# Gated cross-attention with a LoRA feed-forward on 8 cores: new order tables around the gate and the last scores, context loaded first, x of batch 1 loaded sooner, two rests of o on VectorE

## The chip, the cores and the metric

The kernel runs on the 8 cores of one Trainium2 chip. The batch of 16 is divided, 2 per core; the cores don't talk to each other. The metric is the device time of the slowest core, in microseconds (us); lower is better. The engines are named as in the profile: PE is TensorE, ACT is ScalarE, DVE is VectorE, POOL is GpSimd, and SP is SyncE, which here only issues the DMAs.

## What is computed

For each batch of 256 tokens of width 256 (16 heads of 64, 8 experts of rank 4, feed-forward width 1024), in float32:

```python
x = x + tanh(g_xattn) * (softmax(clip(mask(q @ k.T / 8), -5, 5)) @ v @ Wo + bo)
#   q = layernorm(x) @ Wq;  k, v = split(context @ Wkv)
h = layernorm(x)
e = argmax(h @ gate_W.T + gate_b)                  # one expert per token
inter = relu(h @ wi_W.T + wi_b + (h @ lora_A[e].T) @ lora_B[e].T)
x = x + tanh(g_ffn) * (inter @ wo_W.T + wo_b)
```

## The kernel before

Each float32 operand of a matmul is held as a pair: `hi`, rounded to the fast format fp32r, and `lo`, the rest. A product is three passes: hi*hi, lo*hi and hi*lo. So each result of PE is rounded by ACT (out of PSUM, "hi") and then its rest is taken by DVE (PSUM minus hi) or by POOL (SBUF minus hi; POOL takes the rests of what lies in SBUF). Weights come by DMA, ACT rounds a piece ("hi:wq 0.0" in the tables), DVE or POOL takes its rest ("lo:wq 0.0").

A step is written `name batch.part`. In each batch: `ctx` (the context rounded), `x_stats`, `x_rstd`, `x_norm` (layernorm on DVE, POOL, DVE), `xT` (PE transposes x), `q`, `k` (four groups, 12 matmuls each), `v` (four parts, 6 matmuls each), then 8 pairs of heads: `scores` (24 matmuls of half height, of which the trace shows 12), `clip` (DVE), `probs` (ACT takes exp twice, once rounded; POOL takes the rest), `apply` (probs times v, 12 matmuls, the third four of them with the rest of probs), `den` (ACT copies the denominators out of PSUM), `norm` (five DVE instructions divide o). `o` rounds two pairs of o (ACT) and takes their rest (POOL). Then `wo`, `x2`, `x2_stats`, `x2_rstd`, `x2_norm`, `x2T`, `gate` (PE), `choose` (DVE picks the expert), `downT` (PE), `up` and `add_lora` (four parts), `y`, store. `fill` is two 128x128 matmuls on constants whose result nobody reads; eleven more such matmuls open the program. `bounds` turns the mask into limits for `clip` (two tiny DVE instructions). Work of batch 0's feed-forward is laid between the attention of batch 1.

Each engine runs its steps in the order of a table written out by hand (TENSOR_ORDER, SCALAR_ORDER, VECTOR_ORDER, GPSIMD_ORDER, SYNC_ORDER, lines 15 to 59); semaphores tie the engines together. An engine that waits for one step holds up all that stand behind it. q, k, v, xT, gate, downT, up and y share two PSUM banks in turn (`g_ps`), so PE waits before such a step until the rest (`lo`) of the step two turns back has been taken:

```python
before = [u for u in TENSOR[:at] if set(banks_taken(u)) & set(mine)]
if before:
    wait(pe, FREES[before[-1][0]], *before[-1][1:])
```

`scores` uses two other banks by turns (freed by `clip`), `apply` two more (freed by `norm`). `x 1.0` on SP waits until PE has transposed x of batch 0, and all loads behind it in SP's table wait too. L498 is the rest of probs, L813 x_norm and x2_norm, L911 bounds, L920 clip, L795 any rest on DVE, L468 the rest of a weight on POOL, L629 fill, L614 the transposes of x, L685 q, L766 up.

Of the kernel before, what the change touches and what calls it, by code (L numbers as in the profile page):

```python
# [13 lines left out]

TENSOR_ORDER = (
# [9 lines left out]

SCALAR_ORDER = (
# [9 lines left out]

VECTOR_ORDER = (
# [10 lines left out]

GPSIMD_ORDER = (
# [5 lines left out]

SYNC_ORDER = (
# [3 lines left out]


def in_order(text):
# [993 lines left out]
```

## Time and profile before

| | us |
|---|---|
| time, median of 3 runs | 133.84 (133.01 to 142.21) |
| profiled execution, its time | 134.72 |
| profiled execution, span of its slowest core (6) | 132.9 |
| spans of the other seven cores | 129.9 to 130.9 |
| PE busy | 122.7 (92% of the span) |
| DVE busy | 96.2 (72%) |
| ACT busy | 84.2 (63%) |
| POOL busy | 81.5 (61%) |
| DMA | 9.39 MB, nearly all weights loaded in the first 24 us and around 36 us and 63 us |

The span is from the first to the last instruction of a core; the time holds 1.8 us more that lie around it. The page is that of core 6. The granted clock of PE is 1.00 in all its slices.

### The profile page before, as it was taken

To read this page: it belongs to the slowest core of one execution; us is meant where nothing else is said; L and a number is where in the kernel's file an instruction comes from. 1 tells how busy PE (TensorE), PEld (TensorE's weight loads), DVE (VectorE), ACT (ScalarE), POOL (GpSimd) and SP (SyncE) were. 2 spreads that over 40 slices of the span, in tenths; PEclk is the share of its full clock that TensorE was granted. 3 is DMA by queue.
4 is the path that set the end of the run, shared out by engine and by line. 5 is a ranking of instruction groups with operands and counts; after the bars stand their busy time and mean duration, and the time that the engine had idled before them with its cause. 6 is when DMAs were issued, how large, how long until landed. Compare 5 with 4: busy or idle time off the path is not lost.

```text
span 132.9 us, 2671 instructions; the slowest of 8 cores (129.9 to 132.9 us)
## 1 busy us (share of the span) xinstructions
PE 122.7 (92%) x1002; PEld 113.9 (86%) x1002; DVE 96.2 (72%) x207; ACT 84.2 (63%) x132; POOL 81.5 (61%) x67
## 2 busy tenths in 40 slices
PE   5986699999999999999999999887998998999992
PEld 5974668798989999898999999677997998999991
DVE  0062799796889999999989998999888258260621
ACT  3332867899993999999979948649987300101600
POOL 4630294959799489992999975976987553100000
PEclk9999999999999999999999999999999999999999
DMA  3999996000191000000706000000000000110011
GB/s 105 193 292 308 324 306 220 7 0 0 9 353 41 2 5 0 0 0 5 219 20 237 5 0 0 0 0 5 2 0 0 0 5 0 39 39 5 0 39 39
DMA packets 4332, 9.39 MB, mean 71 GB/s; under 512 B 608, under 2 KB 1120, under 8 KB 4320
## 3 DMA queue, kind: packets, MB, share of 16 engines
q1 hardware_dynamic: 4320, 9.22, 22.0%
q8 instruction: 8, 0.13, 0.4%
q14 instruction: 4, 0.03, 0.1%
HBM read 8.70 MB, written 0.52 MB: 69 GB/s over the span
## 4 chain that ended last, share of the span: by engine, by line
PE 48%; DVE 17%; POOL 11%; DMA 8%; ACT 6%; issue 6%; SPq 2%; DVEq 0%; POOLq 0%
PE o_ps L668 10%; DMA w_buf<-in_Wv 8%; PE g_ps L786 7%; PE g_ps L685 5%; POOL probs_lo_part L498 5%; PE s_ps L647 5%; PE s_ps L729 4%; PE g_ps L714 4%; PE s_ps L766 4%; PE g_ps L700 4%; DVE exp_s L920 3%; POOL oT_lo L474 2%; DVE bound L911 2%; POOL wi_lo L468 2%; ACT probs_hi_part L537 2%
## 5 line engine op out<-in xcount | busy, mean ns | idle before, releaser
L498 POOL TENSOR_TENSOR probs_lo_part<-exp_s,probs_hi_part 128x1024 fp32r<-128x1024 f32 x16 | 39.3, 2456 | 10.9 <-ACT exp_s L538 10.8
L920 DVE SCALAR_TENSOR_TENSOR exp_s<-s_ps,bound 128x1024 f32<-128x1024 f32 x16 | 19.5, 1217 | 2.2 <-PE s_ps L647 1.6
L537 ACT ACTIVATE probs_hi_part<-exp_s 128x1024 fp32r<-128x1024 f32 x16 | 16.9, 1056 | 1.0 <-DVE exp_s L920 0.9
L538 ACT ACTIVATE exp_s<-exp_s 128x1024 f32<-128x1024 f32 x16 | 16.7, 1045 | 0.0
L474 POOL TENSOR_TENSOR oT_lo<-o_raw,oT_hi 128x512 fp32r<-128x512 f32 x8 | 10.5, 1309 | 3.7 <-ACT oT_hi L522 3.7
L668 PE MATMUL o_ps<-probs_hi_part,v_hi 128*128 128x256 f32 x64 | 10.7, 289 | 0.2 <-issue 0.2
L668 PE MATMUL o_ps<-probs_lo_part,v_hi 128*128 128x256 f32 x64 | 10.7, 289 | 0.1
L668 PE MATMUL o_ps<-probs_hi_part,v_lo 128*128 128x256 f32 x64 | 10.2, 282 | 0.0
L668 PEld LDWEIGHTS o_ps<-probs_hi_part,v_hi 128*128 128x128 f32 x64 | 8.7, 188 | 1.0 <-issue 0.4
L668 PEld LDWEIGHTS o_ps<-probs_lo_part,v_hi 128*128 128x128 f32 x64 | 8.7, 191 | 0.8 <-POOL probs_lo_part L498 0.7
L522 ACT ACTIVATE oT_hi<-o_raw 128x512 fp32r<-128x512 f32 x8 | 5.0, 629 | 6.3 <-DVE o_raw L833 5.3
L668 PEld LDWEIGHTS o_ps<-probs_hi_part,v_lo 128*128 128x128 f32 x64 | 8.8, 190 | 0.0
L786 PE MATMUL g_ps<-wf_hi,inter_hi 128*128 128x256 f32 x32 | 8.0, 289 | 0.1
L468 POOL TENSOR_TENSOR wq_lo<-w_buf,wq_hi 128x512 fp32r<-128x512 f32 x2 | 3.6, 1798 | 7.0 <-ACT wq_hi L522 7.0
L786 PE MATMUL g_ps<-wf_lo,inter_hi 128*128 128x256 f32 x32 | 7.8, 283 | 0.0
L685 PE MATMUL g_ps<-xT_hi,wq_hi 128*128 128x256 f32 x32 | 5.4, 290 | 2.6 <-DVE xT_lo L795 2.3
L825 DVE STREAM_TRANSPOSE den_T<-o_raw 128x256 f32<-128x256 f32 x16 | 7.0, 438 | 0.9 <-ACT o_raw L545 0.6
L685 PEld LDWEIGHTS g_ps<-xT_hi,wq_hi 128*128 128x128 f32 x32 | 4.4, 188 | 3.7 <-DVE xT_lo L795 2.5
L829 DVE STREAM_TRANSPOSE o_raw<-den_inv 128x256 f32<-128x256 f32 x16 | 7.1, 446 | 0.6
L799 DVE BATCH_NORM_STATS2 stats<-x_in 128x6 f32<-128x256 f32 x6 | 2.4, 421 | 6.9 <-DMA x_in<-in_x 6.8
L647 PE MATMUL s_ps<-qT_hi,kT_hi 64*128 64x256 f32 x64 | 7.4, 308 | 0.0
L544 ACT ACTIVATE o_raw<-o_ps 64x256 f32<-64x256 f32 x16 | 6.1, 381 | 1.8 <-PE o_ps L668 1.5
(165 smaller groups left out, 356.5 us busy)
## 6 DMA issues: line engine op xcount, KB each, us to landing
w_buf<-in_Wk SPq DMA_DIRECT2D x4, 256.0 KB, 8.2
w_buf<-in_Wq SPq DMA_DIRECT2D x4, 256.0 KB, 10.4
w_buf<-in_Wv SPq DMA_DIRECT2D x2, 512.0 KB, 10.5
w_buf<-in_Wo SPq DMA_DIRECT2D x2, 512.0 KB, 11.9
w_buf<-in_wiT SPq DMA_DIRECT2D x2, 512.0 KB, 4.3
w_buf<-in_woT SPq DMA_DIRECT2D x2, 512.0 KB, 4.8
x_in<-in_x SPq DMA_DIRECT2D x3, 256.0 KB, 5.1
c_in<-in_ctxT SPq DMA_DIRECT2D x2, 256.0 KB, 7.6
```

The source lines that it names most:

```text
L468: pool.tensor_tensor(w[1], buf, as_f32(w[0]), ALU.subtract).then_inc(split[name][k], 1)
L474: pool.tensor_tensor(oT[1][:, 2 * k:2 * k + 2, :], o_raw[:, s:s + 2, :], as_f32(oT[0][:, 2 * k:2 * k + 2, :]), ALU.subtract).then_inc(o_lo ...
L498: pool.tensor_tensor(lo, exp_s[:, k % 2, heads, :, :], as_f32(hi), ALU.subtract) \
L537: act.activation(probs[0][:, k % 2, :, :, :], c, ACT.Exp, scale=SCALE).then_inc(exp_hi, 1)
L538: act.activation(c, c, ACT.Exp, scale=SCALE).then_inc(exp_done, 1)
L647: last = pe.matmul(s_ps[a][:, h, j, :], kT[kp][rows, slot, a, keys], qT[qp][rows, slot, a, :], start=j == 0 and n == 0, stop=j == JC - 1 a ...
L668: last = pe.matmul(o_ps[k % 2][:, h, :], v[vp][:, j, k, h:h + 2, :].rearrange("k a d -> k (a d)"), probs[pp][:, k % 2, h, j, :], start=n = ...
L685: last = pe.matmul(ps[:, T * a:T * a + T], wq[wp][:, c, cols], xT[xp][:, c, :], start=n == a == c == 0, stop=n == 2 and a == 1 and c == KC ...
L786: last = pe.matmul(ps[:, 0:D], inter[ip][:, f, 128 * k:128 * k + 128], wf[wp][:, f, :], start=n == f == wp == 0, stop=n == 1 and f == FC - 1)
L825: dve.transpose(den_T[:, :], o_raw[:, slot, :]).then_inc(den_turned, 1)
L829: dve.transpose(o_raw[:, slot, :].rearrange("p (a b) -> p a b", b=32), den_inv[:, :, None].to_broadcast([128, T // 32, 32])).then_inc(inv_ ...
L920: last = dve.scalar_tensor_tensor(exp_s[:, k % 2, :, :, :].rearrange("p h j t -> p (h j) t"), s_ps[k % 2][:, :, :, :].rearrange("p h j t - ...
```

## The change

Only the five tables change; two names in them are new for their engine: `ctx 0.0`, `o 0.2` and `o 1.2` in VECTOR_ORDER take rests that POOL took, and `hi:gate 0.0` goes from DVE to ACT. Of the diff two lines, PE's first:

```diff
-    "fill 0.172, k 0.0, fill 0.173, xT 0.0, k 0.1, q 0.0, v 0.0, scores 0.0, v 0.1, q 0.1, scores 0.1, v 0.2, "
+    "fill 0.219, fill 0.221, k 0.0, fill 0.223, fill 0.208, fill 0.222, xT 0.0, k 0.1, q 0.0, v 0.0, scores 0.0, "
```

In words, what moves besides what the rows below show. SP: before wk0, ctx, x, wk1, wq0, wv0, smalls, ...; now ctx, wk0, x, wq0, wk1, wv0, smalls, and x of batch 1 is the 11th load (was the 15th); wk2 and wk3 go back by several places. PE: scores 0.2 and 0.3 ahead of k 0.2 and v 0.3; scores 0.6 and 0.7 ahead of q 1.1; v 1.1 ahead of scores 1.0; k 1.2 ahead of scores 1.2; scores 1.5 behind x2T 0.0 (was ahead of apply 1.3); add_lora 0.1 behind apply 1.6; in the last up, downT comes after up 1.1 and two add_lora before up 1.3. ACT: the roundings of wi 0.0, wf 0.0 and wf 0.1 come sooner, x2T 0.0 ahead of probs 1.4, o 1.0 later. DVE: x2 0.0 ahead of norm 1.1, up 0.3 ahead of x2_stats 1.0.

At the start of PE's program, where g_ps of L700 is k, L629 the fills and L614 xT:

```order
 L622 MATMUL g_ps<-ident 128x128 x11
-L629 MATMUL o_ps<-ident 128x128 x2
-L700 MATMUL g_ps<-cT_hi,wk_hi 128x256 x4
-L700 MATMUL g_ps<-cT_lo,wk_hi 128x256 x4
-L700 MATMUL g_ps<-cT_hi,wk_lo 128x256 x4
-L629 MATMUL o_ps<-ident 128x128 x2
+L629 MATMUL o_ps<-ident 128x128 x4
+L700 MATMUL g_ps<-cT_hi,wk_hi 128x256 x4
+L700 MATMUL g_ps<-cT_lo,wk_hi 128x256 x4
+L700 MATMUL g_ps<-cT_hi,wk_lo 128x256 x4
+L629 MATMUL o_ps<-ident 128x128 x6
 L614 MATMUL g_ps<-ident,x_in 128x128 x4
```

Six more constant matmuls (twelve records in the trace, where each is two) stand ahead of xT 0.0.

On DVE in the first 25 us, from xT 0.0 to the first instructions of batch 1's statistics:

```order
 L795 TENSOR_TENSOR wq_lo<-w_buf,wq_hi 128x2x256
+L911 TENSOR_SCALAR bound<-rows_in 128x2x2 x2
 L795 TENSOR_TENSOR kT_lo<-g_ps,kT_hi 128x512
 L795 TENSOR_TENSOR wv_lo<-w_buf,wv_hi 128x2x512
 L795 TENSOR_TENSOR qT_lo<-g_ps,qT_hi 128x512
-L911 TENSOR_SCALAR bound<-rows_in 128x2x2 x2
 L795 TENSOR_TENSOR v_lo<-g_ps,v_hi 128x4x2x64
 L920 SCALAR_TENSOR_TENSOR exp_s<-s_ps,bound 128x1024
 L795 TENSOR_TENSOR v_lo<-g_ps,v_hi 128x4x2x64
 L795 TENSOR_TENSOR wv_lo<-w_buf,wv_hi 128x2x512
+L799 BN_STATS stats<-x_in 128x6
 L795 TENSOR_TENSOR qT_lo<-g_ps,qT_hi 128x512
-L799 BN_STATS stats<-x_in 128x6
 L920 SCALAR_TENSOR_TENSOR exp_s<-s_ps,bound 128x1024
+L795 TENSOR_TENSOR wo_lo<-w_buf,wo_hi 128x1024
 L795 TENSOR_TENSOR v_lo<-g_ps,v_hi 128x4x2x64
```

The two bounds instructions go three steps forward, and the rest of wo 0.0 comes straight behind clip 0.1.

On POOL in the last third of its program, from the rest of probs 1.3 on:

```order
 L498 TENSOR_TENSOR probs_lo_part<-exp_s,probs_hi_part 128x1024 x2
 L461 TENSOR_TENSOR rstd<-var_eps,neg_half 128x2
-L515 TENSOR_TENSOR x<-x,rows_in 128x512
+L474 TENSOR_TENSOR oT_lo<-o_raw,oT_hi 128x512
+L468 TENSOR_TENSOR wi_lo<-w_buf,wi_hi 128x2x512
+L498 TENSOR_TENSOR probs_lo_part<-exp_s,probs_hi_part 128x1024 x3
 L474 TENSOR_TENSOR oT_lo<-o_raw,oT_hi 128x512
 L498 TENSOR_TENSOR probs_lo_part<-exp_s,probs_hi_part 128x1024
-L468 TENSOR_TENSOR wi_lo<-w_buf,wi_hi 128x2x512
-L498 TENSOR_TENSOR probs_lo_part<-exp_s,probs_hi_part 128x1024
-L474 TENSOR_TENSOR oT_lo<-o_raw,oT_hi 128x512
-L498 TENSOR_TENSOR probs_lo_part<-exp_s,probs_hi_part 128x1024 x2
+L515 TENSOR_TENSOR x<-x,rows_in 128x512
+L468 TENSOR_TENSOR wf_lo<-w_buf,wf_hi 128x1024
```

The rest of wi 0.1 and of o 1.0 come before probs 1.4, the rest of o 1.1 now stands behind the rests of probs 1.5 and 1.6, and the bias of x2 (L515) goes behind probs 1.7.

## Rows read from the trace of the kernel before

**Rows 1.** The page: its head, and busy time of PE and DVE (share of the span).

```profile
span 132.9 us, 2671 instructions; the slowest of 8 cores (129.9 to 132.9 us)
...
PE 122.7 (92%) x1002; PEld 113.9 (86%) x1002; DVE 96.2 (72%) x207; ACT 84.2 (63%) x132; POOL 81.5 (61%) x67
```

**Rows 2.** Spans and granted clocks of three of the cores.

```profile
core 0: 130.9 us, clock 1.000
core 1: 129.9 us, clock 1.000
...
core 6: 132.9 us, clock 1.000
```

**Rows 3.** Timeline of PE, core 6: start, us, engine, instruction, [idle before, releaser].

```profile
8.54 0.61 PE L629 MATMUL o_ps<-ident 128*128 128x128 f32 x4
9.70 0.66 PE L614 MATMUL g_ps<-ident,x_in 128*128 128x128 f32 x4 [0.56 <-DVE x_in L813]
...
14.31 0.74 PE L685 MATMUL g_ps<-xT_hi,wq_hi 128*128 128x256 f32 x4 [2.33 <-DVE xT_lo L795]
...
24.73 0.74 PE L685 MATMUL g_ps<-xT_hi,wq_hi 128*128 128x256 f32 x4 [0.31 <-DVE qT_lo L795]
```

**Rows 4.** The same of core 0, its transposes of x.

```profile
10.31 0.66 PE L614 MATMUL g_ps<-ident,x_in 128*128 128x128 f32 x4 [1.47 <-DVE x_in L813]
```

**Rows 5.** Timeline of ACT, core 6: the fifth load, rounded as it lands.

```profile
12.42 0.63 ACT L522 ACTIVATE wq_hi<-w_buf 128x512 fp32r<-128x512 f32 x1 [3.09 <-DMA w_buf<-in_Wq]
```

**Rows 6.** Timeline of DVE and POOL, core 6, first 21 us.

```profile
4.55 1.27 POOL L468 TENSOR_TENSOR wk_lo<-w_buf,wk_hi 128x512 fp32r<-128x512 f32 x1 [2.16 <-ACT wk_hi L522]
...
15.86 1.21 DVE L795 TENSOR_TENSOR wv_lo<-w_buf,wv_hi 128x1024 fp32r<-128x1024 f32 x1
15.91 2.31 POOL L468 TENSOR_TENSOR wq_lo<-w_buf,wq_hi 128x512 fp32r<-128x512 f32 x1 [7.04 <-ACT wq_hi L522]
...
17.60 2.57 DVE L911 TENSOR_SCALAR bound<-rows_in 128x4 f32<-128x4 uint8 x2
...
19.17 0.96 POOL L492 MEMSET v_lo<- 128x1024 f32 x1
```

**Rows 7.** Timeline of DVE and POOL, core 6, 23 to 33 us.

```profile
23.54 2.41 POOL L498 TENSOR_TENSOR probs_lo_part<-exp_s,probs_hi_part 128x1024 fp32r<-128x1024 f32 x1 [2.17 <-ACT exp_s L538]
...
23.98 0.69 DVE L795 TENSOR_TENSOR qT_lo<-g_ps,qT_hi 128x512 fp32r<-128x512 f32 x1 [0.83 <-ACT qT_hi L522]
...
28.42 0.74 DVE L813 TENSOR_SCALAR x_in<-x_in,moments,rstd 128x256 f32<-128x256 f32 x2 [0.23 <-POOL rstd L461]
...
29.18 1.22 DVE L795 TENSOR_TENSOR wo_lo<-w_buf,wo_hi 128x1024 fp32r<-128x1024 f32 x1
...
29.52 3.15 POOL L498 TENSOR_TENSOR probs_lo_part<-exp_s,probs_hi_part 128x1024 fp32r<-128x1024 f32 x1 [1.13 <-ACT exp_s L538]
```

**Rows 8.** Busy time by stretch, core 6: length, PE, PEld, DVE, ACT, POOL, clock, DMA.

```profile
50.00:66.00 16.00, 16.00 (x141) 14.61 (x140) 15.32 (x28) 15.69 (x25) 13.14 (x7) 1.00 0.13 36
```

**Rows 9.** Timeline of core 6, 79 to 91 us, around the gate.

```profile
79.98 1.23 DVE L920 SCALAR_TENSOR_TENSOR exp_s<-s_ps,bound 128x1024 f32<-128x1024 f32 x1 [0.42 <-PE s_ps L647]
81.12 0.72 DVE L813 TENSOR_SCALAR x2n<-x,moments,rstd 128x256 f32<-128x256 f32 x2
...
83.84 0.69 DVE L795 TENSOR_TENSOR x2T_lo<-g_ps,x2T_hi 128x512 fp32r<-128x512 f32 x1
...
84.59 0.62 PE L744 MATMUL g_ps<-gate_w_hi,x2T_hi 128*128 128x40 f32 x4 [0.47 <-DVE x2T_lo L795]
...
90.58 0.41 PE L751 MATMUL g_ps<-ident,down_s 128*128 128x128 f32 x2 [1.23 <-DVE down_s L795]
```

**Rows 10.** Timeline of core 6, 93 to 102 us, the last pairs of batch 1.

```profile
93.30 1.30 POOL L474 TENSOR_TENSOR oT_lo<-o_raw,oT_hi 128x512 fp32r<-128x512 f32 x1
...
94.56 2.41 POOL L498 TENSOR_TENSOR probs_lo_part<-exp_s,probs_hi_part 128x1024 fp32r<-128x1024 f32 x1
...
97.03 0.75 PE L668 MATMUL o_ps<-probs_lo_part,v_hi 128*128 128x256 f32 x4
...
98.61 0.45 DVE L825 STREAM_TRANSPOSE den_T<-o_raw 128x256 f32<-128x256 f32 x1 [0.37 <-ACT o_raw L545]
...
101.44 0.74 PE L766 MATMUL g_ps<-x2T_hi,wi_hi 128*128 128x256 f32 x4 [0.41 <-DVE inter_lo L983]
```

66 rows, old and new, of tables (GPSIMD_ORDER, SCALAR_ORDER, SYNC_ORDER, TENSOR_ORDER) are left out of this document.

## The prediction, made before the changed kernel ran

> **What bounds the kernel now.** I read the page first: PE is busy 122.7 us of 132.9, DVE 96.2 [rows 1]. Reordering removes no work, so it can only win back PE's idle time, 132.9 - 122.7 = 10.2 us, part of it fixed (the start, before the constants are there, and the last store). The timeline of PE shows what is left. After q 0.0 at 14.31 PE is nearly gapless to the end; the gaps with a name are 0.31 before q 0.2 [rows 3], 0.47 before gate and 1.23 before downT [rows 9], 0.41 before up 0.3 [rows 10], and about as much again hides in stretched groups. Before 14.31 lie 0.56 ahead of xT and 2.33 ahead of q 0.0 [rows 3]. So nothing the tables do can be worth more than some 5 us, and 2% is 2.7.
>
> The list of cores comes next: core 6 has 132.9, cores 0 and 1 have 130.9 and 129.9 at the same clock [rows 2]. Core 6 is late because its fifth load (Wq, piece 0) landed at 12.42 and ACT stood 3.09 us for it with xT behind it [rows 5]. The ordinary cores follow when x is normed: core 0 starts xT at 10.31, after 1.47 idle [rows 4]. The time is the slowest core's, so these two kinds of core both count.
>
> My working is against the profiled execution: 134.72 us, of which 132.9 is core 6's span and 1.8 lie around it. The median of the runs shown is 133.84, 0.9 lower; I apply the difference to that.
>
> **The start.** PE gets six more fill matmuls, twelve records. Four take 0.61 us, of which some 0.14 is the last one draining, so twelve are 3 x 0.47 = 1.4. Before, the fills ended at 8.54 + 0.61 = 9.15 and xT began at 9.70 [rows 3]; now they end near 10.55. Where x was ready sooner this is a pure loss of 0.85. Core 0, whose x is ready only at 10.31, loses almost nothing. That ctx is loaded first and its rest goes to DVE frees POOL, but the fills stand ahead of k 0.0 too, so nothing comes of it.
>
> Against it stands bounds. Two instructions on 128x4 values took 2.57 us on DVE [rows 6], because they waited: the first for POOL's wq_lo (15.91 + 2.31 = 18.22), the second for the memsets of the ones (19.17 + 0.96 = 20.13). Moved before kT_lo they meet an idle POOL (its next instruction needs the rounding of Wq piece 1, later than this), and the 0.3 us I allow fits where DVE waits for kT_hi anyway. The memsets meet no such DVE instruction later. So clip 0.0 is no longer held by DVE. Counted from the start T of q 0.0 the path to q 0.2 is then PE's own work: q 1.45, v 1.65 (its third pass waits for wv_lo), scores 0.75, v 1.45, a rounding 0.65, two exps 2.0, a rounding 0.6, a rest 0.7 and some 0.3 of hand-overs: T + 9.55, against 24.73 - 14.31 = 10.42 before [rows 3]. That is -0.9.
>
> An ordinary core: +0.65 to +0.85 (fills), -0.9: about -0.2. Core 0: -0.9. A core whose fifth load is late: that load is now Wk piece 1, three roundings ahead of xT's instead of two, so q 0.0 starts at 14.8 rather than 14.31, and the net is -0.4. I take **-0.5** for whatever core is slowest. Bounds of it: -0.9 (nothing is lost to the fills), and +1.4 (bounds costs its 2.57 again, now ahead of kT_lo).
>
> **From 25 to 43 us.** scores 0.2 and 0.3 come before k 0.2 and v 0.3. PE's work is the same and I find each operand there in time: clip 0.1 is done before scores 0.3, and the last to arrive for v 0.3 is its bank, freed by the rest of q 0.2, 0.4 us ahead. x of batch 1 lands early enough in either order (its load waits for xT on SP, and the loads issued before it are still under way then, so the queues don't run dry). DVE has one new risk here, priced below. **0** with it left out.
>
> **From 43 to 77 us.** DVE is busy 15.32 of 16.00 us and ACT 15.69 [rows 8]. The rest of o 0.2 puts 0.7 more on DVE (a rest of 128x512 takes 0.69, rows 7), ahead of clip 1.1, and everything DVE does after it slips by 0.6. ACT has lost a rounding of 1.05 us there (wi 0.0 comes sooner), which gives back about half. So x2 0.1 is some 0.2 late; but DVE then waited 0.42 for scores 1.4 [rows 9], so it is absorbed. **0**, at worst +0.6.
>
> **The gate.** x2T could start 0.8 earlier, since scores 1.5 no longer stands before it. But x2_norm (81.12 + 0.72) follows clip 1.4 in both kernels, and that one follows scores 1.4, which hasn't moved. PE then waits some 0.6 ahead of x2T, in place of the 0.47 ahead of the gate; the rest of x2T stays behind norm 1.2 on DVE (83.84), so gate starts at 84.6 as before, and choose, all DVE, lets downT go at 90.6 [rows 9]. **0**, -0.5 at best, +0.4 at worst: v 1.3's rest now comes after norm 1.3, and apply 1.4's second pass needs it.
>
> **The last pairs.** POOL took the rest of o 1.1 (1.30) between those of probs 1.5 and 1.6, so apply 1.6's third pass ran at 97.03 only, as 94.56 + 2.41 had ended [rows 10]. With o 1.1 behind probs 1.6, that rest is done about 96.05 and apply 1.6 isn't held; apply 1.5 isn't either, since wi 0.1's rest no longer sits before probs 1.5. Then den 1.6 and norm 1.6 come 0.6 earlier (98.61 to 97.95), and with them the rest of up 0.1, which up 0.3 waited for: 101.44 becomes 100.8. What is late next is the rest of probs 1.7, which now has o 1.1 before it: apply 1.7 waits 0.35 in a place where up 0.3 would wait anyway. **-0.65.** The rest of o 1.2 on DVE comes behind norm 1.7, 0.6 before wo needs it. The new order in the last up gives -0.05.
>
> **Sum:** -0.5 - 0.65 - 0.05 = -1.2. 134.72 becomes 133.5, and the median 133.84 becomes 132.7 (rounded up).
>
> **Rivals.**
> *The rest of wo 0.0 meets POOL.* It now comes straight behind clip 0.1, about 0.2 us before POOL ends the rest of probs 0.0 (qT_lo starts 0.44 after it, then 0.6 and 1.15 of DVE, against 2.41; rows 7), and POOL has wk_lo 0.2 ready behind it. The two can't run together: wk_lo took 1.27 alone, wq_lo 2.31 where it started just after wv_lo [rows 6], and probs_lo 3.15 just after wo_lo [rows 7]. Before, wo_lo came first. If POOL goes on, wo_lo starts 1.3 later, the rest of q 0.2 with it, and PE stands about 0.75 before v 0.3: 133.4. If DVE gets in between, wk_lo has 1 us to spare.
> The Trainium skill speaks against the change here: its page SBUF — State Buffer, "Who interferes with whom", says that a VectorE instruction with two inputs in SBUF shuts out a GpSimd instruction that reads SBUF and the other way round, for the whole instruction, whoever starts first. By that rule the stall is there wherever POOL's next one issues first. The trace agrees on the exclusion with the 2.31 against 1.27.
> *x_norm 1.0 behind the rest of probs 0.2: the slower side.* Like bounds, x_norm (L813, 0.74 for two) took its time beside an idle POOL [rows 7]. It now comes after norm 0.0, k 0.2 and v 0.3, and by my count ends only 0.3 us before POOL starts the rest of probs 0.2 (2.41). Past that point DVE stands for up to 2.4 us, with the rest of wq 0.3 and clip 0.3 behind it, and PE some 2.2 in q 0.3: 134.9.
> *The late core drops out.* If no core's fifth load is late in the changed kernel's runs, the slowest is like core 0: 130.9 - 0.9 - 0.7 + 1.8 = 131.1 to 131.5.
> *The tables just trade one wait for another,* as at the gate, and the last pairs too: -0.3, 133.5. It is the first rival's number.
>
> **How the numbers follow.** Forecast 45%, wo_lo against POOL or a traded wait 30%, x_norm 10%, the late core gone 12%, something larger and slower 3%. The range 131.4 to 134.7 leaves out part of the last three. Faster by over 2%, about what a measurement can tell from no change, is below 131.16: 8%. Slower by over 2% is above 136.5: 4%. The rest, 88%, is within.
>
> **What would show it.** In the changed kernel's profile: xT of an ordinary core at 10.3 to 10.6 with no wait before it; bounds under 0.5 us; q 0.2 about 0.2 earlier on ordinary cores; wo_lo on DVE starting within 0.3 us of clip 0.1's end; a wait of 0.6 ahead of x2T 0.0 and none ahead of gate; downT still released by down_s; no gap in apply 1.6, and up 0.3 about 10.2 behind downT (10.86 before). I am wrong if bounds is still slow, if PE has a gap of over 0.5 between 25 and 77 us, or if the choice on DVE ends sooner.

## The result, and the profile after

The changed kernel takes 131.81 us (median of 4 runs, 131.74 to 131.96), the kernel before 134.25 beside it (133.01 to 142.21). In some executions, whatever the kernel, the cores of a die run several per cent slower (142.21 is one), and all ratios leave these out. The ratio is 0.9855, with a 95% interval of 0.9806 to 0.9903: 1.45% shorter, inside the 2% that I called the same. Run a second time among the experiments, it is 131.66 against 133.21, ratio 0.9896 (0.9847 to 0.9945). I had forecast 132.7, range 131.4 to 134.7: in the range, but 0.9 too long.

**The page.** Its head and the busy times, as [rows 1]:

```profile
span 129.7 us, 2695 instructions; the slowest of 8 cores (129.0 to 129.8 us)
...
PE 122.2 (94%) x1014; PEld 114.5 (88%) x1014; DVE 96.6 (75%) x209; ACT 84.5 (65%) x133; POOL 77.0 (59%) x64
```

PE's work is the same (122.7 before, 12 records of fills among the new ones), the span is 3 us shorter, and what PE waits has gone from 10.2 us to 7.5. The cores, as [rows 2]:

```profile
core 0: 129.3 us, clock 0.998
...
core 3: 129.8 us, clock 1.000
```

There is no late core: 129.0 to 129.8, where before it was 129.9 to 132.9. So the two profiles differ by two things, what each core does sooner (1.0 us by the median core, 130.5 and 129.45) and the core that was 2 us behind the rest.

**The start.** Timelines of PE, DVE and POOL on core 3 (start, us, engine, instruction, [idle before, releaser]), which answer to [rows 3, 6, 7]:

```profile
6.38 1.33 PE L629 MATMUL o_ps<-ident 128*128 128x128 f32 x8
...
8.96 1.50 PE L629 MATMUL o_ps<-ident 128*128 128x128 f32 x12
10.68 0.66 PE L614 MATMUL g_ps<-ident,x_in 128*128 128x128 f32 x4 [0.22 <-DVE x_in L813]
12.78 0.70 PE L685 MATMUL g_ps<-xT_hi,wq_hi 128*128 128x256 f32 x4
...
22.52 0.74 PE L685 MATMUL g_ps<-xT_hi,wq_hi 128*128 128x256 f32 x4
...
13.21 0.23 DVE L911 TENSOR_SCALAR bound<-rows_in 128x4 f32<-128x4 uint8 x2
...
22.38 1.21 DVE L920 SCALAR_TENSOR_TENSOR exp_s<-s_ps,bound 128x1024 f32<-128x1024 f32 x1
23.51 1.31 DVE L795 TENSOR_TENSOR wo_lo<-w_buf,wo_hi 128x1024 fp32r<-128x1024 f32 x1
...
31.59 0.73 DVE L813 TENSOR_SCALAR x_in<-x_in,moments,rstd 128x256 f32<-128x256 f32 x2
...
21.33 2.41 POOL L498 TENSOR_TENSOR probs_lo_part<-exp_s,probs_hi_part 128x1024 fp32r<-128x1024 f32 x1 [1.08 <-ACT exp_s L538]
23.70 2.27 POOL L468 TENSOR_TENSOR wk_lo<-w_buf,wk_hi 128x512 fp32r<-128x512 f32 x1
...
32.88 2.39 POOL L498 TENSOR_TENSOR probs_lo_part<-exp_s,probs_hi_part 128x1024 fp32r<-128x1024 f32 x1 [2.06 <-ACT exp_s L538]
```

bounds takes 0.23 us instead of 2.57. xT still waits 0.22 for x, and 0.22 to 0.92 on six of the eight cores, where I had expected the fills to leave no wait. q 0.2 starts 9.74 behind q 0.0 (22.52 - 12.78) and no longer waits. The rest of wo 0.0 took 1.31 us, not the stalled 2.4; POOL's wk_lo, issued right behind its own probs_lo, paid instead (2.27, alone 1.27 in [rows 6]). x_norm 1.0 ended at 32.3, 0.56 us before POOL needed the port.

**The gate and the last pairs.** Core 3 again, timelines of PE, DVE, POOL and ACT, against [rows 9, 10]:

```profile
79.47 0.63 PE L614 MATMUL g_ps<-ident,x2n 128*128 128x128 f32 x4 [0.43 <-DVE x2n L813]
82.44 0.52 PE L744 MATMUL g_ps<-gate_w_hi,x2T_hi 128*128 128x40 f32 x4
...
87.98 0.41 PE L751 MATMUL g_ps<-ident,down_s 128*128 128x128 f32 x2 [0.82 <-DVE down_s L795]
...
97.16 0.74 PE L668 MATMUL o_ps<-probs_lo_part,v_hi 128*128 128x256 f32 x4 [0.25 <-POOL probs_lo_part L498]
...
98.48 0.74 PE L766 MATMUL g_ps<-x2T_hi,wi_hi 128*128 128x256 f32 x4 [0.35 <-DVE inter_lo L983]
...
91.08 2.41 POOL L498 TENSOR_TENSOR probs_lo_part<-exp_s,probs_hi_part 128x1024 fp32r<-128x1024 f32 x1 [0.88 <-ACT exp_s L538]
93.45 1.31 POOL L474 TENSOR_TENSOR oT_lo<-o_raw,oT_hi 128x512 fp32r<-128x512 f32 x1
94.71 2.40 POOL L498 TENSOR_TENSOR probs_lo_part<-exp_s,probs_hi_part 128x1024 fp32r<-128x1024 f32 x1
...
94.85 0.38 ACT L544 ACTIVATE o_raw<-o_ps 64x256 f32<-64x256 f32 x1 [0.23 <-POOL oT_lo L474]
```

The wait has moved from the gate to x2T (0.43), as forecast, and downT is still released by the choice. up 0.3 comes 10.50 behind downT; it was 10.86 in [rows 9, 10].

Cut into stretches by the first matmul of each, an ordinary core of before (core 0) and the core above compare like this (us; worked out from the two timelines of PE):

| stretch | before, core 0 | after, core 3 | difference | forecast |
|---|---|---|---|---|
| q 0.0 to apply 0.0 | 11.81 | 11.25 | -0.56 | -0.9 |
| apply 0.0 to xT 1.0 | 12.00 | 12.00 | 0 | 0 |
| xT 1.0 to wo 0.0 | 33.50 | 33.15 | -0.35 | 0 |
| wo 0.0 to downT | 18.90 | 18.80 | -0.10 | 0 |
| downT to up 0.3 | 10.84 | 10.50 | -0.34 | -0.65 |
| up 0.3 to up 1.0 | 15.74 | 15.80 | +0.06 | 0 |
| up 1.0 to y 1.0 | 7.10 | 6.88 | -0.22 | -0.05 |

The last row but one is +0.1 in the mean over the cores (15.83 against 15.73), so a third of what the last pairs gain is lost again behind up 0.3. And xT 0.0 starts at 10.31 us in the mean over the eight cores, 9.75 before. Two rows of this table are furthest from what I said: a gain of 0.35 where I had none, and half of the forecast one in the last pairs. The experiments are about those, about what made the start shorter, and about the late core.

### The profile page after: what moved, and what is told of

It reads as the page before. It is cut to its first block, busy times and chain, and to the rows that moved or that the text cites. A ratio compares the mean times of both kernels' runs of the same rounds, so it can differ in the third digit from the quotient of the medians.

```text
span 129.7 us, 2695 instructions; the slowest of 8 cores (129.0 to 129.8 us)
## 1 busy us (share of the span) xinstructions
PE 122.2 (94%) x1014; PEld 114.5 (88%) x1014; DVE 96.6 (75%) x209; ACT 84.5 (65%) x133; POOL 77.0 (59%) x64
## 4 chain that ended last, share of the span: by engine, by line
PE 71%; DVE 11%; POOL 6%; DMA 5%; issue 3%; ACT 2%; SPq 1%; ACTq 0%; DVEq 0%; POOLq 0%
PE o_ps L668 13%; PE g_ps L685 9%; PE s_ps L647 8%; PE g_ps L714 8%; PE g_ps L700 8%; PE g_ps L786 7%; PE s_ps L729 5%; DMA x_in<-in_x 5%; PE g_ps L729 4%; PE s_ps L766 4%; POOL probs_lo_part L498 4%; PE g_ps L614 1%; DVE exp_s L920 1%; PE g_ps L766 1%; POOL rstd L461 1%
## 5 line engine op out<-in xcount | busy, mean ns | idle before, releaser
L498 POOL TENSOR_TENSOR probs_lo_part<-exp_s,probs_hi_part 128x1024 fp32r<-128x1024 f32 x16 | 38.6, 2410 | 12.0 <-ACT exp_s L538 11.9
L474 POOL TENSOR_TENSOR oT_lo<-o_raw,oT_hi 128x512 fp32r<-128x512 f32 x6 | 7.8, 1304 | 3.6 <-ACT oT_hi L522 3.6
L522 ACT ACTIVATE xT_hi<-g_ps 128x512 fp32r<-128x512 f32 x3 | 1.8, 594 | 8.9 <-PE g_ps L614 8.9
L522 ACT ACTIVATE kT_hi<-g_ps 128x512 fp32r<-128x512 f32 x8 | 4.8, 595 | 4.1 <-PE g_ps L700 4.0
L832 DVE TENSOR_TENSOR o_raw<-o_ps,o_raw 64x256 f32<-64x256 f32 x16 | 6.7, 416 | 0.5
L833 DVE TENSOR_TENSOR o_raw<-o_ps,o_raw 64x256 f32<-64x256 f32 x16 | 6.8, 428 | 0.2
L461 POOL TENSOR_TENSOR rstd<-var_eps,neg_half 128x2 f32<-128x2 f32 x4 | 2.8, 698 | 7.0 <-DVE var_eps L808 7.0
```

The source lines that it names most:

```text
L474: pool.tensor_tensor(oT[1][:, 2 * k:2 * k + 2, :], o_raw[:, s:s + 2, :], as_f32(oT[0][:, 2 * k:2 * k + 2, :]), ALU.subtract).then_inc(o_lo ...
L498: pool.tensor_tensor(lo, exp_s[:, k % 2, heads, :, :], as_f32(hi), ALU.subtract) \
```

## The experiments

They ran in three groups, each beside the kernel before on the same chip. Its median was 133.57, 133.21 and 133.73 us there, so ratios are compared, and stretches of the profiles where the ratio is too coarse.

### First group: one edit of the change undone

**Fewer fills.** Two pairs of fill matmuls instead of five:

```diff
-fill 0.219, fill 0.221, k 0.0, fill 0.223, fill 0.208, fill 0.222, xT 0.0
+fill 0.219, k 0.0, fill 0.223, xT 0.0
```

> The changed kernel without three of its five pairs of fill matmuls, so with as many as the kernel before. My theory: in the changed kernel xT 0.0 waits for x_norm on most cores (0.22 us on core 3), because x is ready later than in the kernel before, so the extra fills cost nothing: without them xT starts within 0.2 us of where it did, the wait ahead of it grows by some 1.1 us, and the time stays (131.8, at most 0.2 less). Rival, the recorded step: the fills delay xT by 0.65 to 0.85 us, and the time falls by as much (131.1). Second rival: the fills keep TensorE's clock up in the first microseconds, and without them k 0.0 and xT run at the lower level, +0.5 us or more.

133.42 us, ratio 0.9989 (0.9941 to 1.0037). xT starts at 9.86 in the mean over the cores (9.15 to 10.64), against 10.2 in the three runs below. So the fills delay an average core by 0.35, not by nothing as I then thought, and not by 0.65 to 0.85 as forecast. But the last core is where it was, 10.64 (after a wait of 1.31 for x) against 10.55 to 10.80. The time isn't lower than that of the others of this group that kept the fills (0.9971, 0.9979). The second rival holds on some cores: in four of the nine runs here the slowest core is more than 1.2 above the median one, in three of them with a mean clock 0.010 or more below the rest of its die, against one of 29 runs in the three kernels below. What happens on such a core is shown at the end.

**bounds put back** behind the rest of q 0.0:

```diff
-lo:wq 0.0, bounds 0.0, k 0.1, lo:wv 0.0, q 0.0, v 0.0
+lo:wq 0.0, k 0.1, lo:wv 0.0, q 0.0, bounds 0.0, v 0.0
```

> The changed kernel with bounds back behind the rest of q 0.0 on DVE, as before. My theory: its two instructions on 128x4 values take 2.0 to 2.6 us again instead of 0.23, because they meet POOL's rounding of wq and then the memsets; clip 0.0 is late by it and PE reaches apply 0.0 some 0.6 to 0.9 us later counted from xT; time +0.6 to +0.9 (132.5). Rival: the bounds were hidden and the 0.6 us that xT to apply 0.0 lost came from the order around it: bounds slow but apply 0.0 within 0.2 us, time unchanged.

133.14 us, ratio 0.9971 (0.9939 to 1.0002). Timeline of DVE, core 0:

```profile
15.73 1.20 DVE L911 TENSOR_SCALAR bound<-rows_in 128x4 f32<-128x4 uint8 x2
16.85 0.68 DVE L795 TENSOR_TENSOR v_lo<-g_ps,v_hi 128x512 fp32r<-128x512 f32 x1
17.45 1.21 DVE L920 SCALAR_TENSOR_TENSOR exp_s<-s_ps,bound 128x1024 f32<-128x1024 f32 x1
```

It takes 1.20 us, not 2.57, and clip 0.0 starts 4.89 behind q 0.0, against 4.72 in the changed kernel and 5.77 in the kernel before (core 0 of each). q 0.0 to apply 0.0 is 11.25, as in the changed kernel. The rival holds: with bounds back in its old place nearly nothing is lost. The change repaired the spot twice. It also put POOL's second rest of Wq ahead of its memsets, so that in this run bounds only waits for one POOL rounding and not for the row of memsets too.

**norm 0.0 put back** behind the rest of k 0.3:

```diff
-q 0.2, norm 0.0, k 0.2, v 0.3, x_norm 1.0, lo:wq 0.3, clip 0.3, k 0.3, q 0.3
+q 0.2, k 0.2, v 0.3, x_norm 1.0, lo:wq 0.3, clip 0.3, k 0.3, norm 0.0, q 0.3
```

> The changed kernel with norm 0.0 back behind the rest of k 0.3 on DVE, as before. My theory: the 0.35 us that the changed kernel gained between xT 1.0 and wo 0.0, which I had not forecast, is apply 0.2 no longer waiting for the bank that norm 0.0 frees; with norm 0.0 back, a hidden gap of about 0.4 us returns inside apply 0.2, and the time rises by 0.3 to 0.4 (132.15). Rival: the gain came from ACT's earlier roundings or from o 0.2 on DVE, and this run shows the same time within 0.1.

134.42 us, ratio 1.0077 (1.0048 to 1.0105), 1% above the other three of the group. Timeline of PE, core 4, xT 1.0 and the first pass of apply 0.2:

```profile
35.90 0.66 PE L614 MATMUL g_ps<-ident,x_in 128*128 128x128 f32 x4
36.93 0.71 PE L668 MATMUL o_ps<-probs_hi_part,v_hi 128*128 128x256 f32 x4 [0.37 <-ACT probs_hi_part L537]
```

In the changed kernel apply 0.2 starts 0.41 behind xT 1.0, in the one before 0.82, and the trace of before had the difference as 0.16 of "issue":

```profile
36.03 0.65 PE L614 MATMUL g_ps<-ident,x_in 128*128 128x128 f32 x4
36.44 0.72 PE L668 MATMUL o_ps<-probs_hi_part,v_hi 128*128 128x256 f32 x4
```

```profile
38.23 0.66 PE L614 MATMUL g_ps<-ident,x_in 128*128 128x128 f32 x4
39.05 0.71 PE L668 MATMUL o_ps<-probs_hi_part,v_hi 128*128 128x256 f32 x4 [0.16 <-issue]
```

(the first pair is core 3 after, the second core 6 before). With norm 0.0 back it is 1.03. apply 0.2 writes the bank that norm 0.0 frees, and norm 0.0's last instruction on DVE ended at 36.83 in this run, 0.1 ahead of it (36.98 and 37.08 in the kernel before, core 0). That accounts for the 0.35. The row names ACT's rounding of pair 0.3, which happened to end at 36.85; apply 0.2 takes that of pair 0.2, over since 31.73. In the kernel before nothing ended near but norm 0.0, and the row says "issue". The run costs more than 0.4, because norm 0.1 still stood ahead of xT 1.0 on DVE and all behind it came later: xT 1.0 to wo 0.0 is 34.67, 1.5 over the changed kernel. So the 1.5 is not the size of norm 0.0's wait alone.

**The rest of o 1.1 put back** on POOL:

```diff
-probs 1.5, probs 1.6, o 1.1, probs 1.7
+probs 1.5, o 1.1, probs 1.6, probs 1.7
```

and on PE add_lora 0.1 behind up 0.1 again.

> The changed kernel with the rest of o 1.1 on POOL back between those of probs 1.5 and 1.6, and add_lora 0.1 back behind up 0.1. My theory: the move was worth little, because the denominators of pair 1.6 on ACT wait for the rest of o 1.1 in either place (its buffer), so what probs 1.6 gained den 1.6 gave back: +0.3 us (the 0.34 that downT to up 0.3 gained). Recorded step: +0.65 us. Rival: nothing, the gain came from the rest of o 1.2 on DVE: +0.0.

133.22 us, ratio 0.9979 (0.9948 to 1.001). downT to up 0.3 is 10.36 (core 3; 10.33 and 10.32 on cores 4 and 0): *shorter* than the changed kernel's 10.50. In its rows, POOL and PE of core 3:

```profile
89.35 1.30 POOL L474 TENSOR_TENSOR oT_lo<-o_raw,oT_hi 128x512 fp32r<-128x512 f32 x1
90.61 2.41 POOL L498 TENSOR_TENSOR probs_lo_part<-exp_s,probs_hi_part 128x1024 fp32r<-128x1024 f32 x1
93.95 2.40 POOL L498 TENSOR_TENSOR probs_lo_part<-exp_s,probs_hi_part 128x1024 fp32r<-128x1024 f32 x1 [0.93 <-ACT exp_s L538]
...
93.17 0.65 PE L668 MATMUL o_ps<-probs_lo_part,v_hi 128*128 128x256 f32 x4
...
97.53 0.74 PE L766 MATMUL g_ps<-x2T_hi,wi_hi 128*128 128x256 f32 x4 [0.16 <-DVE inter_lo L983]
```

POOL ends probs 1.6 at 93.02 in this order too, just as apply 1.6's third pass can use it (93.17), while ACT's denominators of pair 1.6 need not wait for o 1.1 (0.23 in the changed kernel). But the 0.15 doesn't last: up 0.3 to up 1.0 is 16.0 here and 15.8 in the changed kernel, because wo 1.0, next on PE, waits for the last rounding of o on ACT. That ends 13.60 behind downT here (100.77, 87.17) and 13.55 in the changed kernel (101.53, 87.98). From downT to up 1.0 it is 26.32 against 26.34 in the mean over the cores (26.58 before). So the move that I had counted at -0.65 is worth nothing either way.

### Second group: the changed kernel, and parts alone

**The changed kernel again.**

> The changed kernel itself, beside the others of this group. In the four runs ahead of this one, kernels derived from it showed a granted clock of about 0.81 for 6 to 14 us after some 21 us on nearly every core, while the kernel before kept 1.0 beside them. Theory: the dip comes with the denser start of the changed kernel, so this run shows it too (mean clock 0.978 and 0.989, slowest core near 131.2, time about 133.1, so only 0.3 to 0.4 us below the kernel before). Rival: it belongs to the single edits of those four, and this run is at 131.8 with a clock of 1.0, as in its first profile.

131.66 us against 133.21, ratio 0.9896 (0.9847 to 0.9945), clock 0.999 to 1.000 on all cores. The rival held: here the clock stayed up, as it did for every kernel of this group, so nothing in the change as such forces the dip (more of it at the end).

**Only the order of the loads,** in the kernel before:

```diff
-w:wk 0.0, ctx 0.0, x 0.0, w:wk 0.1, w:wq 0.0, w:wv 0.0, smalls 0.0, w:wq 0.1, w:gate 0.0
+ctx 0.0, w:wk 0.0, x 0.0, w:wq 0.0, w:wk 0.1, w:wv 0.0, smalls 0.0, w:wq 0.1, w:wq 0.2, w:wv 0.1, x 1.0
...
```

> The kernel before with only the order of the loads of the changed kernel. Theory: the load order does nothing to an ordinary core (ctx first, x third: xT within 0.2 us), and the late fifth load of core 6 was chance, so the time is that of before within 0.3 us (133.5). Rival: the new order keeps Wq's piece 0 from being late: slowest core 0.6 to 1 us shorter than before's (132.8). Second rival: ctx's roundings still stand behind those of Wk in this kernel, and x of batch 1 asked for sooner takes bandwidth from Wk and Wv pieces: +0.5.

133.27 us, ratio 1.0016 (0.9979 to 1.0053). Two things lie in this zero. The median core is 130.9, 0.5 slower than before's 130.4, as ACT still rounds in the old order and xT to q 0.0 takes 2.37 to 2.65 on six cores instead of 2.1. And the slowest core stands only 0.6 above the median one of its run (mean of 10 runs), against 0.9 before.

**Only bounds,** in the kernel before, put ahead of the rest of k 0.1:

```diff
-lo:wq 0.0, k 0.1, lo:wv 0.0, q 0.0, bounds 0.0, v 0.0
+lo:wq 0.0, bounds 0.0, k 0.1, lo:wv 0.0, q 0.0, v 0.0
```

> The kernel before with only bounds moved ahead of the rest of k 0.1 on DVE. Recorded step: bounds takes 0.2 to 0.3 us instead of 2.57, clip 0.0 follows at once, q 0.2 comes 0.9 us earlier counted from q 0.0, time -0.6 to -0.9 (132.8). Rival, from the run that put bounds back in the changed kernel and showed apply 0.0 within 0.1 us: what helped is Wq's piece 2 rounded ahead of the memsets on POOL, and bounds alone gives at most -0.3 here, as the third q piece's rest then waits for something else.

132.36 us, ratio 0.9955 (0.9921 to 0.9988): -0.6 us. bounds takes 0.24 (core 0) and q 0.0 to apply 0.0 is 11.26 (11.81 before), the changed kernel's 11.25 to a hundredth. So the step was right, at -0.56 rather than -0.9, and either of the two repairs gives it whole (that on POOL as part of the changed kernel).

**The rest of wo 0.0 one place sooner** on DVE, in the changed kernel, where POOL is in the middle of a rounding:

```diff
-clip 0.1, lo:wo 0.0, v 0.2
+lo:wo 0.0, clip 0.1, v 0.2
```

> The changed kernel with the rest of wo 0.0 on DVE one place sooner, ahead of clip 0.1, where it falls in the middle of POOL's rest of probs 0.0 (2.41 us long). Theory (exclusion for the whole POOL instruction): the rest of wo 0.0 starts or ends only when POOL's instruction does, some 1 us late (it shows 2.2 to 2.6 us instead of 1.31), clip 0.1 and v 0.2 behind it are late, and POOL's wk_lo comes at its own 1.3 us again; the time rises by 1 to 1.5 us. Rival (the two share the port): both go on at about half speed, wo_lo 1.3 to 1.8 us and probs_lo 3.0 or more.

133.63 us, ratio 1.0042 (1.0017 to 1.0067), 2.0 over the changed kernel. Timelines of DVE and POOL, core 0:

```profile
22.05 2.11 DVE L795 TENSOR_TENSOR wo_lo<-w_buf,wo_hi 128x1024 fp32r<-128x1024 f32 x1 [0.25 <-ACT wo_hi L522]
24.08 1.21 DVE L920 SCALAR_TENSOR_TENSOR exp_s<-s_ps,bound 128x1024 f32<-128x1024 f32 x1
...
20.66 2.41 POOL L498 TENSOR_TENSOR probs_lo_part<-exp_s,probs_hi_part 128x1024 fp32r<-128x1024 f32 x1 [1.08 <-ACT exp_s L538]
23.04 2.26 POOL L468 TENSOR_TENSOR wk_lo<-w_buf,wk_hi 128x512 fp32r<-128x512 f32 x1
```

POOL's rounding keeps its 2.41 and ends at 23.07; wo_lo ends at 24.16, 1.09 later, its own length; wk_lo, ready at 23.04, waits it out and ends at 25.30. They exclude each other for whole instructions, and wk_lo doesn't come at its own 1.3 as I had expected. clip 0.1 then starts 3.42 behind the start of POOL's rounding, where it was 1.05, and PE stands 1.35 ahead of v 0.3. This is the price that the change's place for wo_lo, 0.23 before POOL's end, avoids.

### Third group: other mixtures

**The old order of the loads** in the changed kernel.

```diff
-ctx 0.0, w:wk 0.0, x 0.0, w:wq 0.0, w:wk 0.1
+w:wk 0.0, ctx 0.0, x 0.0, w:wk 0.1, w:wq 0.0
...
-w:wk 0.3, ctx 1.0, w:wo 0.1, lora 0.1, w:wf 0.0, w:wi 0.0
+w:wq 0.3, ctx 1.0, w:wi 0.0, lora 0.1, w:wf 0.0
```

> The changed kernel with the order of the loads of the kernel before (Wk piece 0, ctx, x, Wk piece 1, Wq piece 0). Theory, from the run of the new load order alone in the kernel before (+0.26 us): the new order is worth nothing or slightly harmful also here, since x stays third and xT waits for x; with the old order q 0.0 follows xT by 2.1 us as now and the time is within 0.3 us of the changed kernel (131.7 where before is 133.2), the nicer case being -0.2. Rival: x of batch 1, loaded five places later again, now comes too late for its statistics (on DVE ahead of q 0.1 in the changed kernel), DVE stands for it and the time rises by 1 us or more.

134.4 us, ratio 1.0043 (1.0014 to 1.0072). The start is as in the changed kernel (q 0.0 to apply 0.0 11.25 on core 5, x of batch 1 in time for its statistics), so my rival named the wrong load. It is woT's first piece. Timeline of ACT, core 5:

```profile
39.74 1.06 ACT L522 ACTIVATE wf_hi<-w_buf 128x1024 fp32r<-128x1024 f32 x1 [1.51 <-DMA w_buf<-in_woT]
```

The changed order has ACT round it before k 1.0, and its load came too late; xT 1.0 to wo 0.0 takes 34.45, 1.3 more. The load order earns little itself, but the orders of the engines are written for it. And the cores lie further apart: the slowest is 1.3 above the median one (mean of 10 runs; 0.65 in the kernel with o 1.1 on DVE beside it, which has the new order). The wait for woT has a part in that: xT 1.0 to wo 0.0 is 34.37 to 35.19, depending on the core.

**Three moves on the kernel before:** bounds as above, the rest of wi 0.1 ahead of that of probs 1.4 (POOL), and the end of batch 1:

```diff
-up 1.0, up 1.1, up 1.2, downT 1.0, up 1.3, add_lora 1.0, add_lora 1.1, add_lora 1.2
+up 1.0, up 1.1, downT 1.0, up 1.2, add_lora 1.0, add_lora 1.1, up 1.3, add_lora 1.2
```

> The kernel before with three moves taken from the change: bounds ahead of the rest of k 0.1 (DVE), the rest of wi 0.1 ahead of that of probs 1.4 (POOL), and in batch 1's last part the gate's transpose ahead of up 1.2 and up 1.3 behind add_lora 1.1 (PE; choose ahead of y 0.1 on DVE). Theory: these three give the start (-0.57, as the run of bounds alone), the last pairs (downT to up 0.3 from 10.84 to 10.4, since wi 0.1 no longer delays probs 1.5 and what follows on POOL) and the last up (7.10 to 6.88); sum -1.2, time 132.0 where before is 133.2. Rival: the last pairs are not helped by wi 0.1 but by scores 1.5 or the rest of o 1.2 on DVE: then downT to up 0.3 stays at 10.84 and the time is 132.4.

133.58 us, ratio 0.9951 (0.9915 to 0.9987), that of bounds alone. The stretches separate the three: q 0.0 to apply 0.0 11.24 (core 5; -0.57), up 1.0 to y 1.0 6.89 (-0.21, the whole of the changed kernel's gain there), and downT to up 0.3 10.83, nothing. PE, core 5:

```profile
97.90 0.72 PE L766 MATMUL g_ps<-x2T_hi,wi_hi 128*128 128x256 f32 x4 [0.41 <-DVE inter_lo L983]
```

So neither wi 0.1 nor o 1.1 shortened the last pairs.

**The rest of o 1.1 on DVE,** ahead of clip 1.7, in the changed kernel:

```diff
 GPSIMD_ORDER
-probs 1.6, o 1.1, probs 1.7
+probs 1.6, probs 1.7
 VECTOR_ORDER
-norm 1.4, clip 1.7
+norm 1.4, o 1.1, clip 1.7
```

> The changed kernel with the rest of o 1.1 taken from POOL and put on DVE, ahead of clip 1.7, where DVE waits 0.49 us. Theory: POOL goes from probs 1.6 straight to probs 1.7 (1.3 us earlier), den 1.6 no longer waits for that rest, and so the waits of 0.23 in apply 1.7 and 0.31 ahead of up 0.3 go; clip 1.7 comes 0.1 to 0.2 later, which POOL's 1.3 us cover. downT to up 0.3 falls from 10.50 to 10.0, time -0.4 to -0.5 (131.2 where the changed kernel has 131.66). Rival: what bounds there is DVE (norm 1.6 behind clip 1.7 and up 0.0), the 0.6 us put on it come back in full, time +0.1 to +0.3.

132.6 us, ratio 0.9905 (0.9871 to 0.994), level with the changed kernel within what the intervals allow. downT to up 0.3 is 10.63, 0.13 longer, and up 0.3 to up 1.0 16.01, so the 0.3 of the rival is there in full (26.64 from downT to up 1.0, against 26.34). Timelines of DVE and POOL, core 4:

```profile
90.52 0.69 DVE L795 TENSOR_TENSOR oT_lo<-o_raw,oT_hi 128x512 fp32r<-128x512 f32 x1
91.24 1.22 DVE L920 SCALAR_TENSOR_TENSOR exp_s<-s_ps,bound 128x1024 f32<-128x1024 f32 x1
...
90.65 2.83 POOL L498 TENSOR_TENSOR probs_lo_part<-exp_s,probs_hi_part 128x1024 fp32r<-128x1024 f32 x1 [0.89 <-ACT exp_s L538]
94.58 2.41 POOL L498 TENSOR_TENSOR probs_lo_part<-exp_s,probs_hi_part 128x1024 fp32r<-128x1024 f32 x1 [1.11 <-ACT exp_s L538]
```

DVE's rounding holds POOL up (2.83 instead of 2.41), and clip 1.7 starts 3.70 behind downT instead of 3.44, so that probs 1.7, for which POOL was made free, isn't ready: POOL waits 1.11 for it. What ends last there is clip 1.7, through ACT, and not POOL's queue.

**The same with two pairs of fills.**

> As the kernel with the rest of o 1.1 on DVE, and with two pairs of fill matmuls instead of five. Theory: the fills delay xT by 0.3 to 0.45 us in the mean over cores (10.05 to 10.3 against 9.8 in the kernel before and 9.86 in the run without them), so this run is 0.2 to 0.4 us below the one before it. Rival: the slowest core is one whose x is late anyway, and the two runs are equal within 0.1.

133.5 us, ratio 0.9961 (0.9924 to 0.9998), not below the run before it. xT starts at 9.69 in the mean against 10.54, and cores with a mean clock of 0.995 or more have a mean span of 129.2 against 129.6. But the slowest core is 1.3 above the median one, against 0.65 with the fills: in five of the nine runs by more than 1.2, always a core whose mean clock is 0.012 or more below the highest of its die, and in none of the seven runs with the fills. My rival said that the slowest core has its x late anyway. The profile shows more: on its slowest core the clock fell to the lower level (at the end). The fills, which I had priced as a pure loss, spare the slowest core that.

None of these mixtures beats the changed kernel.

## Why the prediction was right, and where not

**The verdict and its base** held: no step of the change takes PE work away, and what could be won was PE's idle time.

**The start (-0.5).** bounds was right in its mechanism and showed 0.23; its term was mis-sized, -0.56 instead of -0.9 (shown by the run of bounds alone; undone in the changed kernel it costs nothing, as the other repair is there). My path of T + 9.55 took 9.74, and ordinary cores of before had needed 10.30 and not core 6's 10.42. The fills were mis-sized too: +0.55 in the mean start of xT by the two profiles, 0.35 by the run without them, against 0.65 to 0.85. Each kernel was profiled once, and the mean start with all the fills was anywhere from 9.78 to 10.54; the spans above say 0.4. And "nothing comes of it" left out what the fills do for the clock. On an ordinary core the two give about -0.1, where I had -0.2.

**25 to 77 us (0).** Here a step failed: "I find each operand there in time" and "0 with it left out". I read PE from xT 1.0 on as gapless; it had a wait of 0.4 inside apply 0.2, of which the trace showed 0.16, as "issue". The scores 0.2 and 0.3, ahead of k 0.2, let clip 0.2 and the denominators of pair 0.0 come sooner, norm 0.0 goes ahead of k 0.2 on DVE, and the wait is gone: -0.35. That norm 0.0 is what apply 0.2 waits for is shown by putting it back. The rest of o 0.2 on DVE was absorbed, as said.

**The gate (0)** went nearly as written: 0.43 ahead of x2T (I said 0.6), none at the gate, downT released by the choice. The stretch changed by 0.1.

**The last pairs (-0.65).** The step that failed is the rest of o 1.1: -0.65 by the forecast, nothing by the run with it put back. I took apply 1.6 as held by POOL alone and had den 1.6 follow. But ACT's denominators of pair 1.6 overwrite the buffer from which the rest of o 1.1 is taken, so moved behind probs 1.6 it holds them ([0.23 <-POOL oT_lo]), and where it is put back wo 1.0 waits for the last rounding of o instead, a chain that I hadn't followed. To up 1.0 the last pairs still gained 0.24. wi 0.1 isn't its source. What the two traces show is norm 1.3 on DVE: it starts 4.92 us before downT (83.06, 87.98) and 4.42 before it in the kernel before (core 0: 84.23, 88.65), as v 1.3's rest now stands behind it; ACT rounds o 1.1 behind it, and so starts probs 1.5 2.25 ahead of downT instead of 1.74 (85.73, 86.91); clip 1.7 follows. I had that swap as a risk of +0.4. This cause wasn't tried by itself and is argued from the traces.

**The last up (-0.05)** was worth -0.22, shown by the run of three moves.

**The rivals.** *wo_lo against POOL* did not come true. DVE, which waited, got in between two POOL instructions that stood back to back, on all eight cores, and wk_lo had the time to spare that I had given it. Of the Trainium skill's rule (SBUF — State Buffer, "Who interferes with whom"), that each shuts the other out for a whole instruction, the trace and the run with wo_lo one place sooner both bear out the exclusion (2.11, 2.26); it didn't decide the time because the meeting lasted only 0.23. *x_norm behind probs 0.2* didn't come true either: x_norm was done 0.56 ahead, where I had counted 0.3. *The late core drops out*, at 12%, is the one that came true beside the forecast's own gains. Where the later dip of the clock (described at the end) was absent, the slowest core stands 0.5 above the median one with the new order of loads (the changed kernel twice, the loads alone, wo_lo sooner; 28 runs, one of them with a core more than 1.2 above) and 0.9 with the old (the kernel before, bounds alone; 32 runs, seven with such a core). That is 0.35 us that I gave to chance. I had looked for its cause in the fifth load alone. But in seven of these eight runs the slowest core had a mean clock of 0.984 to 0.987, where cores otherwise had 0.997 or more. Such a core turned up in 11 of the 32 runs with the old loads, in 2 of 10 with the new loads and the old fills, and in none of the 18 with the new loads and the new fills. Without those runs the spreads are 0.6 and 0.5. That fewer fills bring such cores back is shown by the last run of the third group; how much the order of loads adds wasn't tried where the clock stayed up.

**Luck** has a part in a time within the range: the start and the last pairs were forecast 0.7 too large together, and the fills up to 0.4 too dear; norm 0.0, the gate, the last up and the slowest core gave 0.35, 0.1, 0.2 and 0.35 that I didn't have.

**The sum.** A median core: +0.45 (fills, between its two values), -0.56, -0.35, -0.10, -0.34, +0.10, -0.22, together -1.0 (the two profiles have 130.5 and 129.45, the second group 130.4 and 129.1); the slowest against the median one: -0.35. That is -1.4, the lower of the two measured differences: 1.45% and 1.04% of 134 us are 1.9 and 1.4.

## What to carry to other kernels

A table of orders is one object: edits that look separate repair the same stall twice (bounds, the memsets), or only work together (the loads and ACT's roundings), so price a stretch by what ends last in it after all of them, not edit by edit, and follow it to the next wait behind it: a gain at up 0.3 was gone by wo 1.0. Work that only fills a gap can delay the average core and still help the slowest. When a rounding moves, look at which buffer it reads and who overwrites that next; a queue that gets free earlier brings nothing if its next operand comes from another chain. And a few tenths of "issue" ahead of a matmul whose bank someone must free deserve a look at that someone.

## What the runs showed of the hardware

**Who gets in.** A waiting DVE instruction was let in between two roundings of POOL that stood back to back (wo_lo 1.31 and 2.11, above), but bounds, with POOL's row of memsets before it, stood 2.57 us in [rows 6], and 1.20 when one rounding was in its way.

**The clock falls early.** Two profiles have a core whose granted clock fell in the first 15 us. Core 1 of the last run of the third group (fewer fills), PE and busy time by stretch (length, PE, PEld, DVE, ACT, POOL, clock, DMA share, GB/s):

```profile
10.36 0.65 PE L614 MATMUL g_ps<-ident,x_in 128*128 128x128 f32 x4 [2.07 <-DVE x_in L813]
...
8.00:10.00 2.00, 0.28 (x3) 0.09 (x1) 1.12 (x7) 1.62 (x3) 0.70 (x1) 1.00 0.95 308
10.00:12.00 2.00, 1.64 (x12) 1.47 (x13) 1.82 (x4) 0.95 (x2) 0.00 (x0) 1.00 1.02 319
12.00:15.00 3.00, 3.00 (x17) 3.00 (x16) 2.41 (x6) 1.20 (x2) 0.00 (x0) 0.50 0.99 264
```

and core 3 of the run of bounds alone (old fills, old loads):

```profile
8.00:10.00 2.00, 1.38 (x9) 1.18 (x9) 1.11 (x7) 0.63 (x1) 1.75 (x2) 0.85 1.02 318
10.00:12.00 2.00, 2.00 (x11) 2.00 (x10) 1.02 (x3) 1.03 (x2) 0.00 (x0) 0.50 0.93 278
```

0.50 is the lower level, 1.2 GHz. On both cores PE had been idle before: 2.07 us for x on the first, 0.93 and 0.62 for the context, which landed late, on the second. The first took 1.0 us longer from xT to apply 0.0 than core 3 of its run (14.63 and 13.60), and its span is 131.4, the longest; the second began xT at 11.58, where the other seven did at 9.28 to 10.47, and has 132.0 where they have 129.4 to 130.5. Idle time alone doesn't do it: core 6 of the first run waited 1.82 for x and kept 1.00. And core 6 of [rows 2] was late by its load, at a clock of 1.00. What decides it stays open.

**The clock falls later.** In the first and third group many cores showed a lower granted clock after 21 us. Core 0 of the first group's run with fewer fills:

```profile
15.00:20.00 5.00, 5.00 (x45) 4.15 (x43) 3.47 (x5) 4.00 (x6) 4.26 (x6) 1.00 0.99 288
20.00:25.00 5.00, 5.00 (x34) 4.44 (x32) 4.74 (x10) 5.00 (x10) 4.64 (x3) 0.83 0.61 218
25.00:35.00 10.00, 10.00 (x81) 9.45 (x80) 8.04 (x17) 7.36 (x12) 6.75 (x5) 0.81 0.26 88
35.00:40.00 5.00, 5.00 (x53) 4.87 (x53) 3.98 (x9) 4.80 (x7) 5.00 (x4) 0.98 0.36 143
```

1.00 is the upper level, 2.4 GHz. 0.81 is neither of the two: read microsecond by microsecond, the clock of this core is 0.81 in each from 21 to 35 us, so it isn't a mixture of the levels but a steady value between them. In this profile it ends together on the cores of a die, by 36 us on cores 0 to 3 and by 28 on cores 4 to 7; in the run of o 1.1 put back cores 2 and 3 kept 1.00 while 0 and 1 had it. PE was busy without a gap before it fell (5.00 of 5.00), while it was low, and when it rose. It cost that core 1.4 us: apply 0.0 to xT 1.0 took 13.41 instead of 12.00. In the first group 3 to 8% of the cores of the four kernels kept a mean of 0.995 or more, against 85% for the kernel before beside them; in the third 35 to 50% against 74%; in the second nearly all, of every kernel. I had expected the denser start of the changed kernel to cause it; but the kernel before with three moves, whose start differs by bounds alone, had it too (46%), and the changed kernel itself only ran where no kernel had it. So this stays open, and with it how much of the gain remains on a chip in that condition: in the first group the kernel with o 1.1 put back, whose stretches add up to those of the changed one, was only 0.2% shorter than the kernel before (0.9979).
